# Three-pass node projections, statistics on ScalarE, and a new order of early loads and evictions in a graph-attention and expert kernel

## The chip, the cores and the metric

The kernel runs on one core of a Trainium2 chip. The metric is device microseconds of one execution. A core has five engines with their own instruction queues: TensorE (PE in the rows; its weight loads are PEld), VectorE (DVE), ScalarE (ACT), GpSimd (POOL), and SyncE (SP), which here only issues DMAs. Engines meet through semaphores: an instruction waits until a counter has reached a number, and raises another when it is done.

## The reference

625 nodes with 512 features pass through one graph-attention layer over 20,000 edges and one mixture-of-experts layer with 8 experts, each with a residual. Cut to what matters:

```python
h = nodes @ W + b_w                       # nodes = layernorm(x), 625x512; W 512x512
s_dst = h @ a[:512]; s_src = h @ a[512:]
e = leaky_relu(s_dst[dst] + s_src[src] + b_a, 0.2)
w = exp(e); alpha = w / segment_sum(w, dst)[dst]
x = x + segment_sum(alpha[:, None] * h[src], dst)
# second layer, on layernorm(x): softmax router, one expert a token
h1 = relu(xt @ W1[e] + b1[e]); y = G * (h1 @ W2[e] + b2[e])
x = x + y
```

## The kernel before

**Tiling.** The 625 nodes are five blocks (NB = 5) of 125 rows (BP). W is four row blocks of 128 and two column halves of 256 (HALF). The extended weight tile `wg` has 20 more columns in front of half 0 (router logits and attention scores times W), so a projection of half 0 has 276 columns and one of half 1 has 256. `project(i)` computes one block and half, in the order of HALVES: (0,1), (1,1), (0,0), (1,0), (2,0), (3,0), (4,0), (2,1), (3,1), (4,1). Each is four float32 matmuls, and each of those shows in the trace as two MATMUL records. `evict_h(i)` on DVE takes the result out of PSUM, scales it by the row's inverse deviation and adds the bias. There are three banks for the results, so `project(i)` waits for eviction i-3.

**Edges.** The edges are sorted by destination and cut into 160 chunks of 125, in 16 batches of 10. For batch q, DVE writes one-hot rows into a ring of nine batches (`onehots(q)`, two instructions). PE multiplies the two sides (`count_batch(q)`) and so counts edges between node pairs, in seven banks of 100 destinations. Banks 3 to 5 are the banks of the projections, and the first count in one of them waits for all ten evictions (`opens_bank`). Bank 2 holds, before, the sum of a range check (`test_windows` on PE); the first count in it waits for `bad_flag`, which DVE sets with a one-element copy (line 848) when that sum is there. That first count stands in `count_batch(4)`: its chunk 48 is a 126x109 and a 126x5 matmul, and the 126x5 opens bank 2.

**Around them.** For each block, statistics (`block_stats` on DVE), centring (`centre` on ACT), four transposes (`turn_x` on PE) and a copy out of PSUM (`copy_xnT` on ACT) make the transposed input of the projections. GpSimd turns a variance into an inverse deviation (`inv_std`). `leaky(k)` on DVE and `exp_leaky` on ACT make the edge weights of all pairs, `weigh` multiplies them with the counts, and `aggregate` on PE multiplies the result with h. The first block's aggregation stands in the middle of `count_batch(15)`.

**Order.** Nothing is scheduled by a tool: the order on each engine is the order of the calls in its block of the program, and the tables at the top (EVICT_AT, SMALL_AFTER, STATS_AT) say after which batch of one-hots DVE does what. SP's DMAs leave in program order. `keep_busy` on PE issues matmuls of ones that nothing reads.

Of the kernel before, what the change touches and what calls it, by code (L numbers as in the profile page):

```python
# [5 lines left out]
F32 = mybir.dt.float32  # L6
# [76 lines left out]
def gnn_ffn(nc, x, src, dst, w_gnn, b_w, a, b_a, w_r, b_r, w1, b1, w2, b2, out):  # L83
    ctx = ExitStack()
    with ctx:
# [18 lines left out]
        xnT = sb("xnT", [128, KB, N])  # L104
# [27 lines left out]
        w2_sb = sb("w2_sb", [128, WBUF, KB, D])  # L132

# [43 lines left out]
        mean0 = sb("mean0", [BP, 1])  # L177
# [81 lines left out]
        mean0_ready = sem("mean0_ready")  # L259
# [97 lines left out]
        def _(sp):  # L357
# [58 lines left out]
        def _(pool):  # L416
# [8 lines left out]
            nc.gpsimd.memset(ones_f[:, :], 1.0).then_inc(ones_made, 1)  # L425
# [28 lines left out]
            for b in range(3, NB):  # L454
                inv_std(b)
# [21 lines left out]
            def inv_std2(b):  # L477

                if b == SQUARED:
                    pool.wait_ge(squares2_ready, 1)  # L480
                    link(nc.gpsimd.tensor_scalar(vare[:, 1, b:b + 1], rows[:, b, VAR:VAR + 1], 1.0 / D, EPS, ALU.mult, ALU.add))
                else:
                    pool.wait_ge(var_ready, NB + b + (b < SQUARED))
# [58 lines left out]
        def _(act):  # L542
# [7 lines left out]
            def mean_of_first():  # L550
                act.wait_ge(x_loaded[0], 16)
                nc.scalar.activation(xn[:, 0, :], rows[:, 0, 0:D], ACT.Copy, scale=1.0 / D,
                                     accum_out=mean0[:, :]).then_inc(mean0_ready, 1)

            def centre(b):

                if b == 0:
                    act.wait_ge(mean0_ready, 1)
                else:
                    act.wait_ge(mean_ready, b + 1)  # L560
                nc.scalar.activation(xn[:, b, :], rows[:, b, 0:D], ACT.Identity, bias=mean0[:, :] if b == 0 else mv[:, b, 0:1],
                                     scale=-1.0).then_inc(xn_ready, 1)

            def copy_xnT(b):

# [25 lines left out]
            mean_of_first()  # L591
# [33 lines left out]
            copy_xnT(4)  # L625
# [109 lines left out]
        def _(dve):  # L735
# [18 lines left out]
            def block_stats(b):  # L754
                dve.wait_ge(x_loaded[b], 32 if b == NB - 1 else 16)
# [348 lines left out]
        def _(pe):  # L1104
# [8 lines left out]
            keep_busy(BUSY_START, pb[0])  # L1113
            pe.wait_ge(consts_made, IDENTITY)
# [71 lines left out]
            def project(i):  # L1186
# [330 lines left out]
```

## Time and profile before

| | us |
|---|---|
| median of 3 runs | 142.67 |
| lowest and highest | 142.31, 143.85 |
| profiled execution, its own time | 143.81 |
| its span (first to last instruction) | 142.0 |

The profile is of one execution, which has its own time; 1.81 us of it lie outside the span. In the rows, "start us, us" are an instruction group's start in the span and how long it took from the first start to the last end; a square bracket gives the engine's idle time before it and what ended that. Matmul records overlap, so the step from one start to the next is shorter than the time of one. "By form" rows give busy time in total and the mean of one in ns.

### The profile page before, as it was taken

How to read it: one execution, taken by the hardware profiler on the slowest of the kernel's cores; microseconds unless marked ns; L12 is line 12 of the kernel's file. 1: busy time of each engine (PE TensorE's matmuls, PEld its weight loads, DVE VectorE, ACT ScalarE, POOL GpSimd, SP SyncE). 2: the span in 40 equal slices, each digit the busy share in tenths (PEclk: the TensorE clock that was granted, in tenths of full speed). 3: DMA queues.
4: the chain of work that ended last, by engine and by line, in shares of the span. 5: the costliest groups of instructions: out<-in, count | busy, mean ns of one | idle time of the engine just before them, and what ended most of it. 6: DMA issues, size and time to landing. Idle time of an engine off the chain costs nothing.

```text
span 142.0 us, 2548 instructions
## 1 busy us (share of the span) xinstructions
PE 133.2 (94%) x917; PEld 115.3 (81%) x917; DVE 110.3 (78%) x257; ACT 57.2 (40%) x118; POOL 42.5 (30%) x65
## 2 busy tenths in 40 slices
PE   7999999999999999999998999899999999999910
PEld 7889738888989988788887799698989898998700
DVE  0986999899999308799898579799999988849420
ACT  2744829221389200331725133273737364543000
POOL 7320709000006000239771600006144271802220
PEclk9999999999999999999999999999999999999996
DMA  4999999999940003921212132999998999210011
GB/s 120 286 337 362 253 282 391 387 387 385 386 182 9 5 0 74 420 102 41 60 50 73 38 102 88 319 369 396 268 376 256 370 301 339 89 65 28 5 35 54
DMA packets 15542, 28.72 MB, mean 202 GB/s; under 512 B 2526, under 2 KB 3754, under 8 KB 15398
## 3 DMA queue, kind: packets, MB, share of 16 engines
q1 hardware_dynamic: 13118, 25.83, 53.8%
q0 software_dynamic: 1760, 2.58, 5.9%
q8 instruction: 9, 0.15, 0.4%
q10 hardware_dynamic: 648, 0.10, 0.4%
q14 instruction: 7, 0.06, 0.1%
HBM read 23.81 MB, written 5.51 MB: 206 GB/s over the span
## 4 chain that ended last, share of the span: by engine, by line
PE 63%; DVE 20%; DMA 7%; issue 5%; POOL 1%; DVEq 0%; POOLq 0%
PE pair L1441 15%; PE pair L1199 10%; PE pair L1247 7%; PE pair L1462 5%; PE pair L1464 5%; PE pair L1463 5%; DMA xs_dram<-rows,slot_i 5%; PE pair L1109 4%; PE pair L1276 3%; PE pair L1169 2%; DVE wexp_xsT L822 2%; PE pair L1420 2%; DMA ring_xs<-xs_dram 2%; PE pair L1129 2%; DVE ring_xs L802 2%
## 5 line engine op out<-in xcount | busy, mean ns | idle before, releaser
L1441 PEld LDWEIGHTS pair<-wexp_xsT,w_sb 128*128 128x128 f32 x256 | 29.7, 192 | 0.7 <-DVE wexp_xsT L1053 0.2
L1441 PE MATMUL pair<-wexp_xsT,w_sb 128*128 128x128 f32 x256 | 30.0, 276 | 0.0
L505 POOL DMA_INDIRECT out_dram<-ring_xs x8 | 15.7, 1966 | 41.3 <-DVE ring_xs L1045 41.3
L1276 PE MATMUL pair<-hx,wt_fill 125*125 125x265 f32 (+1 forms) x100 | 23.1, 387 | 0.0
L802 DVE TENSOR_TENSOR ring_xs<-iota_b,key_d 125x1260 bf16<-125x1260 bf16 (+3 forms) x32 | 22.4, 751 | 0.4 <-ACT key_d L598 0.4
L1276 PEld LDWEIGHTS pair<-hx,wt_fill 125*125 125x125 f32 x100 | 18.4, 188 | 2.9
L973 DVE TENSOR_TENSOR w_lo<-w_sb,w_hi 128x2048 fp32r<-128x2048 f32 x8 | 18.3, 2287 | 2.6 <-ACT w_hi L650 2.6
L1199 PE MATMUL pair<-wg,xnT 128*125 128x256 f32 (+1 forms) x80 | 20.1, 402 | 0.0
L650 ACT CAST w_hi<-w_sb 128x2048 fp32r<-128x2048 f32 x8 | 15.1, 1898 | 12.1 <-PE pair L1464 12.1
L1199 PEld LDWEIGHTS pair<-wg,xnT 128*125 128x125 f32 x80 | 15.1, 196 | 2.6
L1462 PE MATMUL pair<-w_hi,h_hi 128*128 128x512 f32 x32 | 13.4, 418 | 0.0
L1247 PEld LDWEIGHTS pair<-ring_xs 125*126 125x126 bf16 x194 | 12.4, 138 | 0.9 <-DVE hx L835 0.2
L1464 PE MATMUL pair<-w_hi,h_lo 128*128 128x512 f32 x32 | 12.6, 395 | 0.0
L1247 PE MATMUL pair<-ring_xs 125*126 125x114 bf16 (+22 forms) x194 | 12.5, 221 | 0.1
L1463 PE MATMUL pair<-w_lo,h_hi 128*128 128x512 f32 x32 | 12.6, 393 | 0.0
L669 ACT ACTIVATE xn<-rows,shift 125x512 f32<-125x512 f32 x5 | 4.1, 814 | 19.7 <-POOL shift L486 19.7
L812 DVE SCALAR_TENSOR_TENSOR wt_fill<-wexp_xsT,pair 125x500 f32<-125x500 f32 x7 | 4.4, 671 | 6.3 <-PE pair L1247 6.3
L1045 DVE SCALAR_TENSOR_TENSOR ring_xs<-pair,ring_xs 128x512 f32<-128x512 f32 x8 | 6.0, 748 | 3.3 <-PE pair L1464 3.3
L447 POOL TENSOR_TENSOR rstd<-vare,minus_half 125x1 f32<-125x1 f32 x5 | 4.5, 898 | 12.9 <-DVE vare L759 12.9
L496 POOL DMA_INDIRECT xs_dram<-rows,slot_i x5 | 6.5, 1291 | 5.8 <-DVE slot_i L967 3.1
L720 ACT ACTIVATE wexp_xsT<-pair,b1T 128x128 f32<-128x128 f32 x16 | 5.8, 365 | 4.7 <-PE pair L1441 4.7
L484 POOL TENSOR_TENSOR rows<-vare,minus_half 125x1 f32<-125x1 f32 x5 | 2.9, 575 | 14.9 <-DVE vare L925 14.8
(159 smaller groups left out, 202.6 us busy)
## 6 DMA issues: line engine op xcount, KB each, us to landing
w_sb<-in_L_ffn_W_dram SPq DMA_DIRECT2D x16, 1024.0 KB, 12.7
xs_dram<-wt_fill SPq DMA_DIRECT2D x1, 2068.0 KB, 13.8
ring_xs<-xs_dram SPq DMA_DIRECT2D x8, 258.5 KB, 4.7
ring_xs<-in_L_ffn_b_dram SPq DMA_DIRECT2D x1, 2048.0 KB, 8.7
rows<-in_x_dram SPq DMA_DIRECT2D x4, 256.0 KB, 6.0
wg<-in_L_gnn_W_dram SPq DMA_DIRECT2D x2, 512.0 KB, 6.3
wt_fill<-in_L_gnn_b_w_dram SPq DMA_DIRECT2D x1, 256.0 KB, 6.8
rows<-in_x_dram SPq DMA_DIRECT2D x1, 224.0 KB
```

Source lines behind the costliest of these rows:

```text
L496: pool.indirect_dma_start(out=xs_dram, out_offset=bass.IndirectOffsetOnAxis(ap=slot_i[:, b:b + 1].bitcast(U32), axis=0), in_=rows[:, b, :] ...
L505: pool.indirect_dma_start(out=out, out_offset=bass.IndirectOffsetOnAxis(ap=xs[:, e, TOK:TOK + 1].bitcast(U32), axis=0), in_=xs[:, e, 0:D], ...
L650: nc.scalar.copy(w2_hi[e % 2][:, :, :], w2_sb[:, e % WBUF, :, :]).then_inc(w2_hi_made, 1)
L802: ins = nc.vector.tensor_tensor(to[:, :, c0:c0 + w].rearrange("p c (w t) -> p c w t", t=2), iota_b[0:CH, i0:i0 + w].rearrange("p (w t) -> ...
L973: nc.vector.tensor_tensor(w2_lo[:, e % WBUF, :, :], w2_sb[:, e % WBUF, :, :], w2_hi[e % 2][:, :, :].bitcast(F32), ALU.subtract).then_inc(w ...
L1199: last = nc.tensor.matmul(h_bank[i % 3][0:BP, 0:at.stop - at.start], xnT[:, k, b * BP:(b + 1) * BP], wg[:, k, at], start=(k == 0), stop=(k ...
L1247: ins = nc.tensor.matmul(count_bank[g][0:SW, c0 - g * GW:c1 - g * GW], ring[0:CH, s, 0:SW], ring[0:CH, s, SW + c0 - lo:SW + c1 - lo], star ...
L1276: return nc.tensor.matmul(to, wt[:, k, b * BP:(b + 1) * BP], hx[:, k, at], start=(k == 0), stop=(k == NB - 1))
L1441: last = nc.tensor.matmul(to, w1_sb[:, e % WBUF, k, f * 128:(f + 1) * 128], xsT[:, e % 2, k, :], start=(k == 0), stop=(k == KB - 1))
L1462: nc.tensor.matmul(to, hi, w_hi, start=(f == 0), stop=False)
L1463: nc.tensor.matmul(to, hi, w2_lo[:, e % WBUF, f, :], start=False, stop=False)
L1464: last = nc.tensor.matmul(to, h1_lo[:, e % 2, f, :], w_hi, start=False, stop=(f == KB - 1))
```

## The change

It does five things. (1) The tile of ones is set by DVE instead of GpSimd; PE's fillers are 7, then 3 more that wait for block 0 of x. (2) SP loads block 1 of x behind W's first loaded half (half 1); expert 3's two weight tiles are loaded after the counting, behind b2, since their buffers now hold parts of W. (3) Blocks 2 to 4 (FULL = 2) are projected in three float32r passes, high times high, high times low, low times high; ACT makes the high parts (`high_w`, `high_wx`, `copy_xnT`), DVE the low ones (`low_w`, `low_wx`, `low_xnT`). (4) The mean of blocks 2 to 4 and the sum of their squares are taken on ACT (`mean_of`, `squares_of`) and finished on GpSimd, instead of `block_stats` on DVE. (5) Evictions 2 to 6 stand one batch earlier on DVE, evictions 7 to 9 and `leaky` behind batch 13 instead of 14; `test_windows` stands behind `count_batch(3)` on PE, and the flag copy behind batch 10 instead of 7 on DVE.

```diff
-BUSY_START = 9
-EVICT_AT = {3: (0, 1), 8: (2,), 9: (3,), 10: (4,), 11: (5,), 12: (6,)}
-SMALL_AFTER = 7
-STATS_AT = {1: 2, 2: 3, 4: 4}
+BUSY_START = 7
+BUSY_LOADED = 3
+EVICT_AT = {3: (0, 1), 7: (2,), 8: (3,), 9: (4,), 10: (5,), 11: (6,)}
+SMALL_AFTER = 10
+FULL = 2
+LOW_X = (4, 7, 8)
+LOW_W = 5
...
             load_x(0)
-            load_x(1)
             for t in (1, 0):
+                if t == 0:
+                    load_x(1)
...
-            for e in range(WBUF):
+            for e in range(WBUF - 1):
                 load_weights(0, e)
             sp.wait_ge(wt_done, NG)
             sp.dma_start(b2_bc, b2.partition_broadcast(128)).then_inc(b2_loaded, 16)
+            load_weights(0, WBUF - 1)
...
+            def high_w():
+                act.wait_ge(wg_loaded[0], 16)
+                act.wait_ge(wg_loaded[1], 16)
+                nc.scalar.copy(wg_hi[0][:, :, H0:HW0], wg[:, :, H0:HW0]).then_inc(wg_hi_made, 1)
+                nc.scalar.copy(wg_hi[1][:, :, :], wg[:, :, HW0:HXW]).then_inc(wg_hi_made, 1)
...
+            def low_w():
+                dve.wait_ge(wg_hi_made, 2)
+                nc.vector.tensor_tensor(wg_lo[0][:, :, H0:HW0], wg[:, :, H0:HW0], wg_hi[0][:, :, H0:HW0].bitcast(F32),
+                                        ALU.subtract).then_inc(wg_lo_made, 1)
+                nc.vector.tensor_tensor(wg_lo[1][:, :, :], wg[:, :, HW0:HXW], wg_hi[1][:, :, :].bitcast(F32),
+                                        ALU.subtract).then_inc(wg_lo_made, 1)
...
+                nc.vector.scalar_tensor_tensor(xnT_lo[:, :, at], turn_bank[b % 2][:, 0:KB * BP].rearrange("p (k n) -> p k n", k=KB),
+                                               -1.0, xnT_hi[:, :, at].bitcast(F32), ALU.mult, ALU.subtract).then_inc(xnT_lo_made, 1)
...
+                if b >= FULL:
+                    pe.wait_ge(xnT_lo_made, b - FULL + 1)
+                    pe.wait_ge(wg_lo_made, t + 1)
+                    if not t:
+                        pe.wait_ge(wx_lo_made, 1)
                 for k in range(KB):
...
+                        nc.tensor.matmul(to, xnT_hi[:, k, n], wg_hi[t][:, k, :], start=(k == 0), stop=False)
+                        nc.tensor.matmul(to, xnT_hi[:, k, n], wg_lo[t][:, k, :], start=False, stop=False)
+                        last = nc.tensor.matmul(to, xnT_lo[:, k, n], wg_hi[t][:, k, :], start=False, stop=(k == KB - 1))
...
             turn_x(4)
-            test_windows()
             project(3)
             project(4)
             count_batch(3)
+            test_windows()
             project(5)
```

On DVE, from one-hot batch 5 to batch 7, this stands before (L756, L757 and L759 are `block_stats`, the ring_xs rows one-hots, the hx rows evictions, flags the flag copy):

```order
L756 BN_STATS stats<-rows 125x6
L757 BN_AGGR mv<-stats 125x2
L759 TENSOR_SCALAR vare<-mv 125x1
L802 TENSOR_TENSOR ring_xs<-iota_b,key_d 125x10x126
L802 TENSOR_TENSOR ring_xs<-iota_b,key_d 125x10x114
L802 TENSOR_TENSOR ring_xs<-iota_b,key_d 125x10x126
L802 TENSOR_TENSOR ring_xs<-iota_b,key_d 125x10x114
L802 TENSOR_TENSOR ring_xs<-iota_b,key_d 125x10x126
L802 TENSOR_TENSOR ring_xs<-iota_b,key_d 125x10x114
L848 CAST flags<-pair 1x1
```

and this at the same place now:

```order
L863 SCALAR_TENSOR_TENSOR xnT_lo<-pair,xnT_hi 128x4x125
L876 TENSOR_TENSOR ring_xs<-iota_b,key_d 125x10x126
L876 TENSOR_TENSOR ring_xs<-iota_b,key_d 125x10x114
L848 TENSOR_TENSOR wg_lo<-wg,wg_hi_51 128x4x256
L850 TENSOR_TENSOR wg_lo_53<-wg,wg_hi_52 128x1024
L876 TENSOR_TENSOR ring_xs<-iota_b,key_d 125x10x126
L876 TENSOR_TENSOR ring_xs<-iota_b,key_d 125x10x114
L876 TENSOR_TENSOR ring_xs<-iota_b,key_d 125x10x126
L876 TENSOR_TENSOR ring_xs<-iota_b,key_d 125x10x114
L863 SCALAR_TENSOR_TENSOR xnT_lo<-pair,xnT_hi 128x4x125
L856 TENSOR_TENSOR wg_lo<-wg,wg_hi_51 128x4x20
L909 SCALAR_TENSOR_TENSOR hx<-pair,rstd,wt_fill 125x276
```

The statistics of block 4 and the flag copy are gone from here, and the low parts of W, of its 20 columns and of blocks 2 and 3 have come in, with eviction 2.

Later on DVE, from one-hot batch 10 to the first `leaky` (wexp_xsT), before and now:

```order
L802 TENSOR_TENSOR ring_xs<-iota_b,key_d 125x10x126
L802 TENSOR_TENSOR ring_xs<-iota_b,key_d 125x10x114
L835 SCALAR_TENSOR_TENSOR hx<-pair,rstd,wt_fill 125x276
L802 TENSOR_TENSOR ring_xs<-iota_b,key_d 125x10x126
L802 TENSOR_TENSOR ring_xs<-iota_b,key_d 125x10x114
L835 SCALAR_TENSOR_TENSOR hx<-pair,rstd,wt_fill 125x276
L802 TENSOR_TENSOR ring_xs<-iota_b,key_d 125x10x126
L802 TENSOR_TENSOR ring_xs<-iota_b,key_d 125x10x106
L835 SCALAR_TENSOR_TENSOR hx<-pair,rstd,wt_fill 125x276
```

```order
L876 TENSOR_TENSOR ring_xs<-iota_b,key_d 125x10x126
L876 TENSOR_TENSOR ring_xs<-iota_b,key_d 125x10x114
L909 SCALAR_TENSOR_TENSOR hx<-pair,rstd,wt_fill 125x276
L929 CAST flags<-pair 1x1
L876 TENSOR_TENSOR ring_xs<-iota_b,key_d 125x10x126
L876 TENSOR_TENSOR ring_xs<-iota_b,key_d 125x10x114
L909 SCALAR_TENSOR_TENSOR hx<-pair,rstd,wt_fill 125x276
L876 TENSOR_TENSOR ring_xs<-iota_b,key_d 125x10x126
L876 TENSOR_TENSOR ring_xs<-iota_b,key_d 125x10x106
L876 TENSOR_TENSOR ring_xs<-iota_b,key_d 125x10x126
L876 TENSOR_TENSOR ring_xs<-iota_b,key_d 125x10x106
L896 SCALAR_TENSOR_TENSOR wexp_xsT<-pair,hx,diag_tile 125x625 x2
```

Before, the evictions shown are 4, 5 and 6; now they are 5 and 6, and the flag copy stands behind eviction 5.

On PE, from the end of `count_batch(2)` to `count_batch(4)`, before (L1207 is `test_windows`) and now (L1304 is `test_windows`; the three lines of `project(4)` repeat for each of its four row blocks, of which the first is shown, and then the first of `project(5)`):

```order
L1199 MATMUL pair<-wg,xnT 125x276 x4
L1129 MATMUL pair<-ident,xn 128x125 x4
L1207 MATMUL pair<-bad,ones_f 1x1 x6
L1199 MATMUL pair<-wg,xnT 125x276 x8
L1247 MATMUL pair<-ring_xs 126x106 x10
L1199 MATMUL pair<-wg,xnT 125x276 x4
L1247 MATMUL pair<-ring_xs 126x114 x8
L1247 MATMUL pair<-ring_xs 126x109
L1247 MATMUL pair<-ring_xs 126x5
```

```order
L1291 MATMUL pair<-wg,xnT 125x276 x4
L1214 MATMUL pair<-ident,xn 128x125 x4
L1291 MATMUL pair<-wg,xnT 125x276 x4
L1295 MATMUL pair<-wg_hi_51,xnT_hi 125x276
L1296 MATMUL pair<-wg_lo,xnT_hi 125x276
L1297 MATMUL pair<-wg_hi_51,xnT_lo 125x276
...
L1344 MATMUL pair<-ring_xs 126x106 x10
L1304 MATMUL pair<-bad,ones_f 1x1 x6
L1295 MATMUL pair<-wg_hi_51,xnT_hi 125x276
L1296 MATMUL pair<-wg_lo,xnT_hi 125x276
L1297 MATMUL pair<-wg_hi_51,xnT_lo 125x276
```

`project(4)` is now 12 matmuls in place of four, and `test_windows` has moved from before `project(3)` to behind `count_batch(3)`.

## Rows read from the trace of the kernel before

**Rows 1.** The page: GB/s moved by DMA, in 40 equal slices of the span.

```profile
GB/s 120 286 337 362 253 282 391 387 387 385 386 182 9 5 0 74 420 102 41 60 50 73 38 102 88 319 369 396 268 376 256 370 301 339 89 65 28 5 35 54
```

**Rows 2.** The chain that ended last, 42 to 49 us (start us, us, what).

```profile
42.56 0.40 DVE hx L835
43.01 5.80 PE pair L1247 x98
```

**Rows 3.** Timeline of DVE.

```profile
6.42 0.69 DVE L756 BATCH_NORM_STATS2 stats<-rows 125x6 f32<-125x512 f32 x1 [0.21 <-DMA rows<-in_x_dram]
...
8.35 2.62 DVE L802 TENSOR_TENSOR ring_xs<-iota_b,key_d 125x1260 bf16<-125x1260 bf16 x4 [0.41 <-ACT key_d L598]
...
12.33 0.19 DVE L770 SCALAR_TENSOR_TENSOR cat<-pair,wr_sb 128x32 f32<-128x32 f32 x1 [1.08 <-issue]
...
13.23 0.69 DVE L756 BATCH_NORM_STATS2 stats<-rows 125x6 f32<-125x512 f32 x1
...
14.24 1.43 DVE L802 TENSOR_TENSOR ring_xs<-iota_b,key_d 125x1260 bf16<-125x1260 bf16 x2
...
25.78 0.15 DVE L848 CAST flags<-pair 1x1 int32<-1x1 f32 x1 [0.42 <-PE pair L1207]
...
30.84 0.49 DVE L835 SCALAR_TENSOR_TENSOR hx<-pair,rstd,wt_fill 125x276 f32<-125x276 f32 x1
...
34.79 0.50 DVE L835 SCALAR_TENSOR_TENSOR hx<-pair,rstd,wt_fill 125x276 f32<-125x276 f32 x1 [0.32 <-PE pair L1199]
...
37.81 2.42 DVE L822 SCALAR_TENSOR_TENSOR wexp_xsT<-pair,hx,diag_tile 125x625 f32<-125x625 f32 x3
```

**Rows 4.** Timeline of PE.

```profile
1.04 4.21 PE L1109 MATMUL pair<-ones_f 128*128 128x128 f32 x18 [1.04 <-POOL ones_f L425]
5.34 1.10 PE L1121 MATMUL pair<-ident,key_f 80*125 80x80 f32 x4
...
8.43 2.58 PE L1199 MATMUL pair<-wg,xnT 128*125 128x256 f32 x8
...
12.09 1.07 PE L1158 MATMUL pair<-ident,wg 128*128 128x128 f32 x8
...
22.86 2.09 PE L1199 MATMUL pair<-wg,xnT 128*125 128x276 f32 x8
...
32.65 2.10 PE L1199 MATMUL pair<-wg,xnT 128*125 128x276 f32 x8
...
36.74 5.36 PE L1199 MATMUL pair<-wg,xnT 128*125 128x256 f32 x24
41.94 6.88 PE L1247 MATMUL pair<-ring_xs 125*126 125x114 bf16 x113
48.67 4.64 PE L1276 MATMUL pair<-hx,wt_fill 125*125 125x265 f32 x20
```

**Rows 5.** Groups by form, whole run: busy us, mean ns of one.

```profile
L973 DVE TENSOR_TENSOR w_lo<-w_sb,w_hi 128x2048 fp32r<-128x2048 f32 x8 | 18.3, 2287 | 2.6 <-ACT w_hi L650 2.6
L650 ACT CAST w_hi<-w_sb 128x2048 fp32r<-128x2048 f32 x8 | 15.1, 1898 | 12.1 <-PE pair L1464 12.1
...
L812 DVE SCALAR_TENSOR_TENSOR wt_fill<-wexp_xsT,pair 125x500 f32<-125x500 f32 x7 | 4.4, 671 | 6.3 <-PE pair L1247 6.3
L1391 PEld LDWEIGHTS pair<-hot_near,xn_hi 125*128 125x128 f32 x12 | 2.3, 188 | 0.5 <-issue 0.4
```

**Rows 6.** Timeline of PE, float32r matmuls of 256 columns.

```profile
74.20 0.28 PE L1393 MATMUL pair<-hot_near,xn_lo 125*128 125x256 f32 x1
74.32 0.28 PE L1391 MATMUL pair<-hot_near,xn_hi 125*128 125x256 f32 x1
```

**Rows 7.** Timeline of ACT.

```profile
4.16 0.63 ACT L552 ACTIVATE xn<-rows 125x512 f32<-125x512 f32 x1
...
4.92 0.72 ACT L561 ACTIVATE xn<-rows,mean 125x512 f32<-125x512 f32 x1
...
20.50 0.57 ACT L589 COPY wt_fill<-pair 11x512 f32<-11x512 f32 x1 [2.61 <-PE pair L1169]
```

More of the change, by code:

```diff
@@ L132, in gnn_ffn @@
         w2_sb = sb("w2_sb", [128, WBUF, KB, D])
+        xnT_hi = over("xnT", KB * FULL * BP, "xnT_hi", [128, KB, N - FULL * BP])
+        xnT_lo = over("wt_fill", ROW + 3, "xnT_lo", [128, KB, N - FULL * BP])
+        slot3 = (WBUF - 1) * KB * D
+        wg_hi = [over("w2_sb", slot3, "wg_hi0", [128, KB, HW0]), over("w1_sb", slot3, "wg_hi1", [128, KB, HALF])]
+        wg_lo = [ctx.enter_context(nc.sbuf_tensor("wg_lo0", [128, KB, HW0], F32R)),
+                 over("w1_sb", slot3 + KB * HALF, "wg_lo1", [128, KB, HALF])]
         ring_xs = sb("ring_xs", [128, RING * OHW // 2])
@@ L258, in gnn_ffn @@
         mean_ready = sem("mean_ready")
-        mean0_ready = sem("mean0_ready")
+        mean_a_ready = sem("mean_a_ready")
+        squares_ready = sem("squares_ready")
+        wg_hi_made = sem("wg_hi_made")
+        wg_lo_made = sem("wg_lo_made")
+        wx_hi_made = sem("wx_hi_made")
+        wx_lo_made = sem("wx_lo_made")
+        xnT_lo_made = sem("xnT_lo_made")
         var_ready = sem("var_ready")
@@ L444, in inv_std @@
             def inv_std(b):
-                pool.wait_ge(var_ready, b + 1)
+                if b < FULL:
+                    pool.wait_ge(var_ready, b + 1)
+                else:
+                    pool.wait_ge(squares_ready, b - FULL + 1)
+                    link(nc.gpsimd.tensor_scalar(vare[:, 0, b:b + 1], square_sum[:, b:b + 1], 1.0 / D, EPS, ALU.mult, ALU.add))
                 nc.gpsimd.tensor_tensor(rstd1[:, b:b + 1], vare[:, 0, b:b + 1], minus_half[:, :], ALU.pow).then_inc(rstd_ready, 1)
-            for b in range(3):
+            for b in range(FULL):
                 inv_std(b)
@@ L453, in _ @@
             nc.gpsimd.tensor_scalar(ba_part[:, 1:2], ba_bc[:, :], SLOPE, None, ALU.mult).then_inc(ba_parts_made, 1)
-            for b in range(3, NB):
+            for b in range(FULL, NB):
                 inv_std(b)
@@ L548, in _, with mean_of @@
             nc.scalar.activation(warm[:, :], ones_f[0:BP, 0:1], ACT.Exp)
[L550 to L553, printed above, removed]
+            def mean_of(b):
+                if b == NB - 1:
+                    act.wait_ge(x_loaded[b], 32)
+                else:
+                    act.wait_ge(x_loaded[b], 16)
+                nc.scalar.activation(xn[:, b, :], rows[:, b, 0:D], ACT.Copy, scale=1.0 / D,
+                                     accum_out=mean_a[:, b:b + 1]).then_inc(mean_a_ready, 1)
@@ L555, in centre @@
             def centre(b):
-                if b == 0:
-                    act.wait_ge(mean0_ready, 1)
-                else:
-                    act.wait_ge(mean_ready, b + 1)
-                nc.scalar.activation(xn[:, b, :], rows[:, b, 0:D], ACT.Identity, bias=mean0[:, :] if b == 0 else mv[:, b, 0:1],
-                                     scale=-1.0).then_inc(xn_ready, 1)
+                if b == 1:
+                    act.wait_ge(mean_ready, b + 1)
+                else:
+                    act.wait_ge(mean_a_ready, max(b, 1))
@@ L564, in copy_xnT, with squares_of @@
+                nc.scalar.activation(xn[:, b, :], rows[:, b, 0:D], ACT.Identity,
+                                     bias=mv[:, b, 0:1] if b == 1 else mean_a[:, b:b + 1], scale=-1.0).then_inc(xn_ready, 1)
+            def squares_of(b):
+                act.wait_ge(xn_ready, b + 1)
+                nc.scalar.activation(hx[:, b, H0:HXW], xn[:, b, :], ACT.Square,
+                                     accum_out=square_sum[:, b:b + 1]).then_inc(squares_ready, 1)
             def copy_xnT(b):
                 act.wait_ge(xn_turned, b + 1)
-                nc.scalar.activation(xnT[:, :, b * BP:(b + 1) * BP],
-                                     turn_bank[b % 2][:, 0:KB * BP].rearrange("p (k n) -> p k n", k=KB), ACT.Copy,
+                to = xnT[:, :, b * BP:(b + 1) * BP] if b < FULL else xnT_hi[:, :, (b - FULL) * BP:(b - FULL + 1) * BP]
+                nc.scalar.activation(to, turn_bank[b % 2][:, 0:KB * BP].rearrange("p (k n) -> p k n", k=KB), ACT.Copy,
@@ L569, in copy_xnT, with high_wx @@
                                      scale=-1.0).then_inc(xnT_ready, 1)
+            def high_w():
[3 more added lines that the diff above has]
+                nc.scalar.copy(wg_hi[1][:, :, :], wg[:, :, HW0:HXW]).then_inc(wg_hi_made, 1)
+            def high_wx():
+                act.wait_ge(wx_copied, 1)
+                act.wait_ge(wr_centred, 1)
+                nc.scalar.copy(wg_hi[0][:, :, 0:H0], wg[:, :, 0:H0]).then_inc(wx_hi_made, 1)
@@ L604, in _ @@
             copy_w_turn(1)
+            mean_of(2)
             centre(2)
@@ L608, in _ @@
             copy_xnT(2)
+            high_w()
+            fill_bias()
+            mean_of(3)
             centre(3)
-            fill_bias()
             copy_wx()
@@ L616, in _ @@
             nc.scalar.copy(b1T[:, :], b1_ps).then_inc(b1_copied, 1)
+            high_wx()
+            mean_of(4)
             centre(4)
+            squares_of(2)
+            squares_of(3)
+            copy_xnT(4)
             act.wait_ge(key_d_made, 1)
@@ L779, in build_columns @@
                 nc.vector.tensor_reduce(cat_s[:, :], cat_b[:, :, :].rearrange("p k c -> p c k"), AX_X, ALU.add).then_inc(cat_b_made, 1)
+            nc.vector.memset(ones_f[:, :], 1.0).then_inc(ones_made, 1)
             make_keys()
             block_stats(0)
-            block_stats(1)
             dve.wait_ge(keys_copied, 1)
@@ L841, in _ @@
                     build_columns()
-                if q in STATS_AT:
-                    block_stats(STATS_AT[q])
+                if q == LOW_X[0]:
+                    low_xnT(2)
+                if q == LOW_W:
+                    low_w()
+                if q == LOW_X[1]:
+                    low_xnT(3)
+                    low_wx()
+                if q == LOW_X[2]:
+                    low_xnT(4)
                 for i in EVICT_AT.get(q, ()):
```

43 lines of the change are left out of this document (30 added, 13 removed).

## The prediction

> **What bounds the kernel now.** I read the chain that ended last first, then the timelines of DVE and PE over the first 55 us, since the change touches nothing behind the first aggregation except one pair of weight loads. PE has no idle time in it from its first matmul until `project(6)` ends at 34.75 (the rows have no bracket, and of the groups between them none has); DVE waits 0.32 us for that and evicts at 34.79 [rows 3, 4]. So this stretch is PE's, with DVE 0.3 us behind. From there PE goes on with `repeat_sdst`, projections 7 to 9 and the counts; it waits once more, for eviction 9, which starts at 42.56, and the last 98 of the 113 count records begin at 43.01 [rows 2, 4]. The first 15 are done by about 42.8 (0.058 us each), so this wait is only 0.2 us. At 48.67 the first aggregation starts [rows 4], and all behind it follows from that. I therefore price the change by one number: when the first aggregation starts.
>
> **The start.** PE's fillers are 18 records at 0.213 us from 1.04 [rows 4]; the ones from DVE instead of GpSimd can save 0.1 us at most. Now 14 records end near 4.2, block 0 is there at 4.16, when ACT starts on it [rows 7], and six records behind a fresh weight load end near 5.7. The keys start at 5.7 instead of 5.34 [rows 4]: +0.35. TensorE's clock column reads full from the start, but the durations say otherwise: eight records of 128 columns take 1.07 us at 12.09, which is 0.12 a record with the last one's tail, where the fillers take 0.23 [rows 4]. So PE ran at the lower level (1.2 GHz) first and at 2.4 GHz by 12 us; the eight records of `project(0)`, 2.58 us from 8.43 [rows 4], hold the step: at 0.427 a record of 256 columns before and 0.216 after it, some three records are slow, so it lies near 9.8. If it rises at the same moment again, more work lies at the higher level, and of the 0.35 us +0.2 is left at the sum of the router weights, for which DVE waits 1.08 us until 12.33 [rows 3].
>
> Block 1 of x now queues behind 512 KB of W. At some 330 GB/s (slices 2 to 4) [rows 1] that is 1.6 us more: 8.0 instead of 6.4 [rows 3]. DVE takes its statistics (1.0) behind the keys, and the one-hots start near 9.0 instead of 8.35 [rows 3]. This is hidden: two batches and the column copies (2.9) bring DVE to 11.9, and it still waits, until 12.5. W's half 1 comes sooner, but the fillers in front of `project(0)` run to 8.43 before and later now, so this buys nothing.
>
> **DVE up to the flag.** Removed: three `block_stats` of 1.0 (13.23 to 14.24), so 3.0, and the wait of 0.42 before the flag copy [rows 3], which now lies later. Added: two subtractions of 1,024 columns, half of the 2.29 us that 2,048 take, so 2.3; three low parts of 500 columns from PSUM at 0.59 a step (0.67 with its tail), so 1.8; 0.15 for 80 columns [rows 5]. That is 4.2. One eviction more (0.42) stands before batch 10 ends. With the start's +0.2, batch 10, which ends at 30.84 [rows 3], ends at 30.84 + 0.2 + 4.2 - 3.0 - 0.4 + 0.4 = 32.2. Bounds of the added 4.2: 3.5 if the column copies overlap better than the rows, 6.5 if the strided reading of `wg` costs the two large ones twice. I take 4.2, for the rows are the same operation in the same types.
>
> **ACT and GpSimd.** ACT gains two casts of 1,024 columns, half of 1.9 each [rows 5], three means at 0.76 and three sums of squares at about 0.8 [rows 7]: 6.2 us, where it has gaps. One place shows: casts, bias, mean and centre of block 3 end near 20.9, while the products in front of `turn_x(3)` end at 20.5 [rows 7], 20.7 with the start; PE waits 0.2. The squares of block 4 end near 29.3 and GpSimd's power behind them near 31; eviction 6 wants them at 34, so 3 us are spare. GpSimd's other work behind it is not wanted before 43.
>
> **PE up to the flag.** `project(2)` starts 0.4 later than its 22.86 [rows 4]. A float32r pass of 256 columns steps by 0.12 [rows 6]; 276 columns by this make 0.126, and 12 passes 1.5, against 1.9 for eight float32 records (2.09 with the tail) [rows 4]. `project(4)` needs the low 20 columns, which DVE has at 26.1, and PE comes at 27.7: no wait. It saves 0.4, `project(5)` 0.4; `test_windows` only moves. `count_batch(4)` starts at 31.75, and its chunk 48 reaches bank 2 at 32.3. **Here the change makes a new wait**: bank 2 opens on `bad_flag`, and DVE now copies the flag behind batch 10 and eviction 5: 32.2 + 0.42 + 0.15 gives 32.75. PE stands 0.45 us, with three counts and `project(6)` queued behind it, and DVE's own eviction 6 waits for these. Counts 0.2, projection 1.5, tail 0.25: eviction 6 starts at 34.7 instead of 34.79. So this whole stretch gains 0.1: DVE's added work is paid with what the passes save.
>
> **From eviction 6 to the aggregation.** `project(7)` followed eviction 6 by 1.95 us (36.74 less 34.79) [rows 3, 4]; DVE's one-hots do not stand between. Now 36.65. Projections 7 to 9 are 36 passes of 0.118, so 4.25 against 5.2 (36.74 to 41.94): they end at 40.9. 15 counts, to 41.8. Eviction 9 stands behind two `leaky` (0.78 each) [rows 3], evictions 7 and 8, and a third `leaky`, in reach at 41.0 and done at 41.5: the old 0.2 us wait is gone too. 98 counts take 5.66 (43.01 to 48.67): the first aggregation starts at 47.45, 1.2 us sooner. DVE's lateness is covered here: two `leaky`, batches 14 and 15 and two `weigh` end near 46.8, 0.6 us before PE needs them. If that cover were gone, each microsecond of DVE would cost one.
>
> **Loads.** Expert 3's 2 MB now leave behind b2, near 54, when the slices on both sides of b2's burst (420) move 0 to 102 GB/s [rows 1]; at that pace or a little under both end near 65, while the expert is wanted near 99. Some of its bytes meet the first row scatter, which nobody waits for alone. Priced at nothing, for it is over 10 us before the last scatter; without that cover it would cost the transfer's own 5 us at most.
>
> **The sum.** The span becomes 142.0 - 1.2 = 140.8, the profiled execution's 143.81 becomes 142.6. The median of the three runs lies 1.14 below that execution. If that is an offset, it becomes 141.45. It may be the clock: had it risen before the first transposes, near 6.2, the kernel before would be some 1.2 us faster (PE reaches the router sum near 10.9, and DVE's wait of 1.08 goes), but the changed one only 0.6, because its DVE then stands on block 1 of x (11.9). Against such a run the gain is 0.6, so 142.05. I take the middle, **141.7**.
>
> The Trainium skill (page "TensorE: Matmul & The Clock Gate", Part 1, the HAM clock gate) says that the moment of the rise varies from run to run, because the monitor is not restarted with the kernel. One profile can't show that; the 1.5 us between the shortest and the longest run would fit it.
>
> **Rivals.**
> A. The flag doesn't hold PE, since DVE's low parts are cheaper or overlap (end 3.5), and PE alone sets eviction 6 near 34.1: 1.8 us gained, 140.9. For it: only 0.45 us of wait. Against: each added piece has a row.
> B. Slower: the two subtractions of W on DVE. At twice the price (4.6) everything from batch 6 on comes 2.3 later, the flag at 35.0, and 1.2 gained becomes 1.1 lost: 143.8. It decides from 1.2 us more than I priced. For it: they read rows 532 columns apart. Against: the nearest row is the same subtraction, only contiguous [rows 5].
> C. The passes save nothing, because they go at the pace of a weight load, 188 ns each [rows 5], instead of 118. Then a projection is 2.3 us, projections 4 to 9 cost 2.6 more than before instead of 2.1 less, and the time is near 145.8. Against: in the placing of rows, stationary tiles change with each pass, and the steps are 0.12 [rows 6].
> D. The clock falls otherwise between the two kernels (later by 3 us in the changed one costs PE 1.5, of which DVE's wait hides little; earlier gives back 0.6): 140.7 to 143.3.
>
> **How the numbers follow.** A measurement of this kernel tells about 1% from no change, 1.4 us. My forecast (gain 0.6 to 1.3) 0.47; A 0.24; B 0.15; C 0.04; D 0.10. Faster by over 1% (under 141.2) takes A but for a little, a fifth of mine and a third of D: 0.34. Slower by over 1% (over 144.1) takes a third of B, C and a bit of D: 0.10. The rest, 0.56, is the same. The range leaves out the far ends of A, most of C and the far half of B: 140.4 to 143.4.
>
> **What would show it.** Right: PE's idle time of 0.3 to 0.6 us at chunk 48, ended by the flag copy; `project(4)` at 1.5 to 1.7 us; eviction 6 within 0.3 us of 34.7; no wait before the 98 counts; the aggregation near 47.4; the rest shifted as a whole. Wrong: DVE's subtractions over 1.4 us, one-hots ready only when PE has waited for them in batches 14 and 15, PE's low clock level past 10 us, or row scatters that land later behind their issue than before.

## The result and the profile after

| | before | after |
|---|---|---|
| median us (22 runs each) | 143.36 | 141.74 |
| lowest and highest | 141.65, 144.79 | 140.93, 143.07 |
| profiled execution, its own time | 143.81 | 141.28 |
| its span | 142.0 | 139.5 |

The changed kernel is faster: ratio 0.9945, 95% interval 0.9925 to 0.9965, some 0.8 us. (The ratios here and below leave out runs over 1.5% above the fastest of their kernel, here nine of the 22 before and one after, so they lie nearer to 1 than a ratio over all runs, whose means are 143.30 and 141.82.) The forecast time of 141.7 us was met, but "the same", no change that a measurement tells, was forecast as the likeliest (0.56), and the gain is told from no change without doubt. Also, 0.8 us is what is left of two things that work against each other, as the experiments show.

The timeline of PE, after, answers to [rows 4] (a start, a duration, the line, and in brackets the idle time before it and what ended it):

```profile
1.10 4.84 PE L1190 MATMUL pair<-ones_f 128*128 128x128 f32 x20 [1.10 <-DVE ones_f L833]
5.74 0.70 PE L1204 MATMUL pair<-ident,key_f 80*125 80x80 f32 x4
...
25.60 0.49 PE L1295 MATMUL pair<-wg_hi,xnT_hi 128*125 128x276 f32 x1
25.93 0.29 PE L1296 MATMUL pair<-wg_lo,xnT_hi 128*125 128x276 f32 x1
26.06 0.29 PE L1297 MATMUL pair<-wg_hi,xnT_lo 128*125 128x276 f32 x1
...
27.33 0.73 PE L1344 MATMUL pair<-ring_xs 125*126 125x106 bf16 x10
...
29.98 0.67 PE L1344 MATMUL pair<-ring_xs 125*126 125x114 bf16 x9
31.45 0.34 PE L1344 MATMUL pair<-ring_xs 125*126 125x5 bf16 x3 [0.81 <-DVE flags L929]
31.78 0.36 PE L1295 MATMUL pair<-wg_hi,xnT_hi 128*125 128x276 f32 x1
...
35.46 0.36 PE L1295 MATMUL pair<-wg_hi,xnT_hi 128*125 128x256 f32 x1
...
39.81 6.62 PE L1344 MATMUL pair<-ring_xs 125*126 125x114 bf16 x113
46.28 4.64 PE L1373 MATMUL pair<-hx,wt_fill 125*125 125x265 f32 x20
```

The reader is to see four things. The fillers run into the key transposes without a pause, and these take 0.70 us instead of 1.10. A pass of 276 columns steps by 0.13. At chunk 48 PE stands 0.81 us for the flag copy, the wait that was not there before. And the 113 counts now run through without the old wait for eviction 9, up to an aggregation that starts 2.39 us sooner (46.28 against 48.67 [rows 4]). From there to the end the spans are alike, 93.2 and 93.3 us.

The timeline of DVE, after, answers to [rows 3]:

```profile
8.38 2.62 DVE L876 TENSOR_TENSOR ring_xs<-iota_b,key_d 125x1260 bf16<-125x1260 bf16 x4
...
11.32 0.19 DVE L822 SCALAR_TENSOR_TENSOR cat<-pair,wr_sb 128x32 f32<-128x32 f32 x1
...
19.09 1.22 DVE L848 TENSOR_TENSOR wg_lo<-wg,wg_hi 128x1024 fp32r<-128x1024 f32 x1
20.23 1.22 DVE L850 TENSOR_TENSOR wg_lo<-wg,wg_hi 128x1024 fp32r<-128x1024 f32 x1
...
24.13 0.67 DVE L863 SCALAR_TENSOR_TENSOR xnT_lo<-pair,xnT_hi 128x500 fp32r<-128x500 f32 x1
24.72 0.23 DVE L856 TENSOR_TENSOR wg_lo<-wg,wg_hi 128x80 fp32r<-128x80 f32 x1
...
30.85 0.51 DVE L909 SCALAR_TENSOR_TENSOR hx<-pair,rstd,wt_fill 125x276 f32<-125x276 f32 x1
31.26 0.14 DVE L929 CAST flags<-pair 1x1 int32<-1x1 f32 x1
31.33 1.46 DVE L876 TENSOR_TENSOR ring_xs<-iota_b,key_d 125x1260 bf16<-125x1260 bf16 x2
33.57 0.51 DVE L909 SCALAR_TENSOR_TENSOR hx<-pair,rstd,wt_fill 125x276 f32<-125x276 f32 x1 [0.79 <-PE pair L1297]
```

The sum for the router is taken at 11.32 without a wait (12.33 after 1.08 of waiting before). From here to the flag copy no row of DVE has a bracket, and then DVE pays PE's wait back: eviction 6 stands 0.79 us for `project(6)`, which stood behind the flag. The chain that ended last says the same, after:

```profile
21.36 2.86 DVE ring_xs L876 x4
24.22 0.58 DVE xnT_lo L863
...
30.85 0.51 DVE hx L909
31.45 0.34 PE pair L1344 x3
```

Up to the flag the chain runs along DVE, then it goes to PE. Of the 2.39 us, 1.01 are there at the router sum, 0.21 come by eviction 6 (34.79 to 33.57, less 1.01), and 1.17 between eviction 6 and the aggregation.

### The profile page after: what moved, and what is told of

The parts are those of the page before. It is cut to its first block, busy times and chain, and to the rows that moved or that the text cites. A ratio compares the mean times of both kernels' runs of the same rounds, so it can differ in the third digit from the quotient of the medians.

```text
span 139.5 us, 2623 instructions
## 1 busy us (share of the span) xinstructions
PE 130.0 (93%) x943; PEld 114.5 (82%) x943; DVE 111.7 (80%) x255; ACT 63.1 (45%) x133; POOL 43.2 (31%) x67
## 4 chain that ended last, share of the span: by engine, by line
PE 53%; DVE 30%; DMA 7%; issue 6%; POOL 1%; DVEq 0%; POOLq 0%
PE pair L1538 15%; DVE ring_xs L876 8%; PE pair L1344 6%; PE pair L1559 5%; PE pair L1561 5%; PE pair L1560 5%; DMA xs_dram<-rows,slot_i 5%; PE pair L1190 4%; PE pair L1373 3%; PE pair L1517 2%; DMA ring_xs<-xs_dram 2%; DVE hx L909 2%; DVE rows L984 2%; PE pair L1295 2%; DVE stats L987 2%
## 5 line engine op out<-in xcount | busy, mean ns | idle before, releaser
L1344 PE MATMUL pair<-ring_xs 125*126 125x114 bf16 (+22 forms) x194 | 12.5, 221 | 0.8 <-DVE flags L929 0.8
L1291 PE MATMUL pair<-wg,xnT 128*125 128x256 f32 (+1 forms) x32 | 8.0, 393 | 0.0
L1295 PE MATMUL pair<-wg_hi,xnT_hi 128*125 128x276 f32 (+1 forms) x24 | 7.3, 304 | 0.0
L1559 PEld LDWEIGHTS pair<-w_hi,h_hi 128*128 128x128 f32 x32 | 6.0, 189 | 1.4 <-issue 0.5
L745 ACT COPY wexp_xsT<-pair 128x512 f32<-128x512 f32 x6 | 3.5, 587 | 8.1 <-PE pair L1517 8.1
```

Source lines behind the costliest of these rows:

```text
L1291: last = nc.tensor.matmul(to, xnT[:, k, b * BP:(b + 1) * BP], wg[:, k, at], start=(k == 0), stop=(k == KB - 1))
L1295: nc.tensor.matmul(to, xnT_hi[:, k, n], wg_hi[t][:, k, :], start=(k == 0), stop=False)
L1344: ins = nc.tensor.matmul(count_bank[g][0:SW, c0 - g * GW:c1 - g * GW], ring[0:CH, s, 0:SW], ring[0:CH, s, SW + c0 - lo:SW + c1 - lo], star ...
L1559: nc.tensor.matmul(to, hi, w_hi, start=(f == 0), stop=False)
```

## The experiments

Each of these was timed several times beside the kernel before; four single runs follow at the end. Ratios are to the kernel before. "Aggregation" is the start of the first one in the one profile of each.

| run | what | median us (runs) | ratio, 95% | aggregation |
|---|---|---|---|---|
| (after) | all five parts | 141.74 (22) | 0.9945 [0.9925, 0.9965] | 46.28 |
| E1 | part 1 alone | 142.85 (12) | 1.0002 [0.9965, 1.0038] | 47.21 |
| E2 | all but part 1 | 141.99 (12) | 0.9944 [0.9901, 0.9986] | 47.88 |
| E3 | flag copy behind batch 9 | 140.42 (6) | 0.9835 [0.9778, 0.9892] | 45.71 |
| E4 | float32 projections | 142.93 (12) | 1.0015 [0.9978, 1.0053] | 47.86 |
| E5 | old places of evictions | 141.76 (12) | 0.9945 [0.9919, 0.9972] | 47.26 |
| E6 | low parts of W on GpSimd | 143.53 (12) | 1.0066 [1.0032, 1.0099] | 47.88 |
| E7 | block 1 loaded first | 141.12 (6) | 0.9899 [0.9841, 0.9956] | 46.71 |
| E8 | the kernel before again | 142.66 (8) | 1.0006 [0.9956, 1.0057] | 47.08 |
| E9 | E3 and E7 | 140.75 (6) | 0.9834 [0.9782, 0.9886] | 45.47 |
| E10 | E3 and E5 | 141.63 (12) | 0.9889 [0.9850, 0.9928] | 46.66 |
| E11 | E3 and E4 | 142.32 (12) | 0.9958 [0.9921, 0.9996] | 46.60 |
| E12 | 0.7 us more on DVE | 142.24 (12) | 0.9964 [0.9922, 1.0005] | 47.95 |

My theory: DVE's order up to the flag copy sets when PE goes on at chunk 48, so the flag takes back part of what the passes give. The rivals: the fillers and the clock made the gain; or the earlier evictions did; or the passes alone, with the flag's wait covered.

**E3, the flag one batch sooner.** The range check's sum has long been there; only the place of the copy on DVE changes.

```diff
-SMALL_AFTER = 10
+SMALL_AFTER = 9
```

> The changed kernel with the flag copy behind batch 9 instead of 10 on DVE. Path theory (PE stands 0.8 us on the flag, and eviction 6 and all behind it follow PE): the wait at chunk 48 is gone, eviction 6 starts near 32.8 instead of 33.6 in the same clock state, the first aggregation near 45.6 instead of 46.3, 0.6 to 0.8 us less than the changed kernel: 141.0. Rival (DVE's one-hots set eviction 6 and the weighing sets the aggregation): under 0.2 us less.

Measured: 1.1% less than the changed kernel, about 1.3 us between the medians; by the two intervals the difference lies between some 0.5 and 1.7%. Its timeline of PE:

```profile
30.37 0.81 PE L1344 MATMUL pair<-ring_xs 125*126 125x114 bf16 x12
31.03 0.37 PE L1295 MATMUL pair<-wg_hi,xnT_hi 128*125 128x276 f32 x1
...
39.11 6.75 PE L1344 MATMUL pair<-ring_xs 125*126 125x114 bf16 x113
45.71 2.66 PE L1373 MATMUL pair<-hx,wt_fill 125*125 125x265 f32 x11
```

and of DVE:

```profile
30.07 0.14 DVE L929 CAST flags<-pair 1x1 int32<-1x1 f32 x1
```

Nine and three counts are one group of twelve: no wait. This profile's one-hots start at 9.02, not 8.38; in the changed kernel's order the flag would then stand near 31.9, 22.88 us behind them, PE would wait some 1.05 us, and the aggregation, 37.90 us behind the first one-hots there (46.28 less 8.38), would start at 46.92 instead of 45.71. By this estimate from the two profiles the flag costs 1.2 us, and the 0.81 lies on the low side. With the flag sooner, a late start of DVE hardly reaches PE: in E9's profile the one-hots start at 7.83, 1.19 sooner than in E3's, and the aggregation at 45.47, only 0.24 sooner.

**E12, more work on DVE ahead of the flag.** A statistics instruction that nobody reads, ahead of a one-hot batch:

```diff
+                if q == 6:
+                    nc.vector.bn_stats(stats[:, 0, :], xn[:, 0, :])
```

> The changed kernel with one more operation on DVE, statistics of 512 columns that nobody reads (0.70 us by the block_stats rows), behind batch 6; the flag copy stays behind batch 10. Path theory (all of DVE's work in front of the flag lies on the path): 0.7 us more than the changed kernel, 142.4, PE's wait at chunk 48 longer by 0.7. Rival (PE's own work or the run's clock sets the time): under 0.2 us more.

Its timeline of PE at chunk 48:

```profile
32.96 0.34 PE L1346 MATMUL pair<-ring_xs 125*126 125x5 bf16 x3 [1.46 <-DVE flags L931]
```

One-hots started at 9.32 here, 0.94 later than in the changed kernel's profile, so the flag was due at 31.26 + 0.94 + 0.70 = 32.90, and is at 32.76. In the profile DVE's time passes to the flag one for one. It passes on to the aggregation too: in the profiles that have the passes, all of DVE's work, the flag behind batch 10 and no wait for the router sum, the aggregation stands 37.90 (changed kernel), 37.95 (E5) and 37.87 us (E7, whose one-hots start at 8.84) behind the first one-hots, and 38.63 in E12, which is 0.73 more for 0.70 of added work. The median is 0.5 us higher; the ratios (0.9964 and 0.9945) have intervals that overlap, so the times alone decide neither for the theory (0.7 us) nor for its rival (under 0.2).

**E4 and E11, the passes.** float32 matmuls of the same tiles, the low parts still made (so DVE's work stays):

```diff
-  nc.tensor.matmul(to, xnT_hi[:, k, n], wg_hi[t][:, k, :], start=(k == 0), stop=False)
-  nc.tensor.matmul(to, xnT_hi[:, k, n], wg_lo[t][:, k, :], start=False, stop=False)
-  last = nc.tensor.matmul(to, xnT_lo[:, k, n], wg_hi[t][:, k, :], ...)
+  last = nc.tensor.matmul(to, xnT_hi[:, k, n].bitcast(F32), wg[:, k, at], ...)
```

> The changed kernel with float32 matmuls for blocks 2 to 4 again; the parts are still split on ACT and DVE, the low ones (zero for x, since its high part keeps full precision here) are used by nobody. Path theory: projections 4 and 5 use up the 0.8 us that PE stood on the flag, projection 6 costs 0.4 us and projections 7 to 9 0.95: the first aggregation 1.3 us later, 143.0, so that the passes are the whole gain. Rival (DVE decides throughout): up to 0.3 us more than the changed kernel.

> The changed kernel with the flag copy behind batch 9 and float32 matmuls for blocks 2 to 4 (the split parts are still made and used by nobody, and x's low parts are zero). Theory (with no wait for the flag all six projections count): 2.0 us more than with the flag behind batch 9 alone, 142.4, and no better than float32 with the flag behind batch 10 (142.9) by more than 0.5. Rival (the passes are worth only what projections 7 to 9 give): 1.0 us more, 141.4.

E4's timeline of PE:

```profile
26.12 2.02 PE L1295 MATMUL pair<-wg,xnT_hi 128*125 128x276 f32 x8
...
30.97 1.16 PE L1343 MATMUL pair<-ring_xs 125*126 125x114 bf16 x12
...
36.20 5.36 PE L1295 MATMUL pair<-wg,xnT_hi 128*125 128x256 f32 x24
41.39 6.62 PE L1343 MATMUL pair<-ring_xs 125*126 125x114 bf16 x113
```

Without the passes, but with their work on ACT and DVE, the whole gain is gone (1.0015). Projections 7 to 9 take 5.19 us (36.20 to 41.39) instead of 4.35 (35.46 to 39.81). The slower PE comes later to chunk 48, and waits less there: the twelve counts take 1.16, which is 0.35 over E3's 0.81, where the changed kernel's take 1.81 (29.98 to 31.79), 1.0 over it. With the flag out of the way the passes are worth more, by ratios whose intervals don't settle it: 1.2% between E11 and E3 (1.24% to E9, which was timed beside E11), 1.8 us, against 1.0 between E4 and the changed kernel.

**E5 and E10, the evictions one batch sooner.** Undone:

```diff
-EVICT_AT = {3: (0, 1), 7: (2,), 8: (3,), 9: (4,), 10: (5,), 11: (6,)}
+EVICT_AT = {3: (0, 1), 8: (2,), 9: (3,), 10: (4,), 11: (5,), 12: (6,)}
...
-                if q == 13:
+                if q == 14:
```

> The changed kernel with part (5)'s evictions undone on DVE: evictions 2 to 6 one batch later again, and leaky with evictions 7 to 9 behind batch 14; the flag copy stays behind batch 10. Path theory: the flag comes 0.3 us sooner, but eviction 6 starts 0.9 us later than in the changed kernel, and PE waits for eviction 9 again: the first aggregation 1.3 to 1.5 us later, 143.1. Rival (only the flag and the passes matter, DVE's order behind them is covered): within 0.3 us of the changed kernel or 0.3 us less.

> The changed kernel with the flag copy behind batch 9 and the evictions and leaky one batch later again. Theory (the earlier evictions bought nothing in the changed kernel because they held back the flag; without that cover they count): eviction 6 behind batch 12 on DVE, 0.9 to 1.2 us later than with the flag behind batch 9 alone: 141.4. Rival (the eviction order buys nothing anywhere): 140.4 within 0.2 us.

E5 missed by its whole size: the same ratio as the changed kernel. One eviction less stands ahead of the flag, which comes 22.44 us behind the first one-hots (31.75 less 9.31) instead of 22.88; eviction 6 comes 0.45 later behind them (25.64 instead of 25.19), and the aggregation at the same distance (37.95 and 37.90). With the flag at batch 9 they do count: 0.8 us by the ratios (0.9889 against 0.9834), whose intervals overlap, and 0.9 between the medians of E10 and E9, which were timed side by side. E10's timeline of PE says where, at the repeated scores:

```profile
33.44 1.09 PE L1313 MATMUL pair<-diag_tile,ones_f 125*125 125x125 f32 x8
35.32 0.69 PE L1313 MATMUL pair<-diag_tile,ones_f 125*125 125x12 f32 x4 [0.79 <-ACT diag_tile L682]
```

The tile ACT makes there comes from eviction 6, which stands at 34.35.

**E7 and E9, the load of block 1.** `load_x(1)` directly behind `load_x(0)`, ahead of W, as before the change; the rest of part 2 stays.

> The changed kernel with the load order undone: block 1 of x in front of W's first half. Theory that DVE's start on block 1 comes through the flag onto the path: DVE's one-hots start at 8.2 in each run instead of 8.4 to 9.0, 0.2 to 0.6 us less, 141.3, and a narrower spread. Rival (W's half lands later, project(0) and the router sum with it, and DVE waits for that instead): the same within 0.2 us, or up to 0.4 us more where the clock rose early.

> The changed kernel with two edits: the flag copy behind batch 9, and block 1 of x in front of W's first half again. Theory (with the flag sooner PE alone sets eviction 6, and DVE's start is covered): the same as the flag behind batch 9 alone, 140.4 within 0.3 us. Rival (the load order is worth something by itself, as the 141.1 with block 1 first let one think): 0.3 to 0.6 us less, 140.0.

E7 is at 0.9899, between the changed kernel and E3, with intervals that overlap both; E9 is at 0.9834, where E3 is at 0.9835. The later load costs some half a per cent by the ratios, which the intervals don't tell from nothing, and with the flag at batch 9 no cost shows. E7's one profile doesn't show the theory's early start: its one-hots start at 8.84, behind keys that came late. Whether DVE stands on block 1 differs from profile to profile. In the changed kernel's, DVE waits for the keys and not for block 1:

```profile
6.96 0.49 DVE L838 TENSOR_TENSOR key_d<-keyT,shift 125x320 bf16<-125x320 f32 x1 [0.82 <-ACT keyT L638]
7.37 0.69 DVE L808 BATCH_NORM_STATS2 stats<-rows 125x6 f32<-125x512 f32 x1
```

and in E3's it waits for block 1 (1.13 us in E5's, 0.91 in E12's):

```profile
8.00 0.69 DVE L808 BATCH_NORM_STATS2 stats<-rows 125x6 f32<-125x512 f32 x1 [0.72 <-DMA rows<-in_x_dram]
```

**E6, W's low parts on GpSimd.** The two `tensor_tensor` of `low_w` on GpSimd, ahead of the inverse deviations of blocks 2 to 4.

> The changed kernel with W's two low parts made by GpSimd, between the inverse deviations of blocks 1 and 2, instead of by DVE; the flag copy stays behind batch 10. Path theory (DVE's added work comes onto the path through the flag): the flag 2.2 us sooner, no wait at chunk 48, as good as the flag behind batch 9: 140.4, 1.3 us less than the changed kernel. Rival (GpSimd's 2.5 us each, by the xn_lo rows of the kernel before, or its sharing of memory ports with DVE, delay project(4) or the one-hots): 141.5 to 142.

A miss, and no test of the flag, since it slowed DVE. Its timeline of GpSimd and then of DVE:

```profile
17.17 2.37 POOL L477 TENSOR_TENSOR wg_lo<-wg,wg_hi 128x1024 fp32r<-128x1024 f32 x1 [3.46 <-ACT wg_hi L612]
19.50 2.93 POOL L479 TENSOR_TENSOR wg_lo<-wg,wg_hi 128x1024 fp32r<-128x1024 f32 x1
```

```profile
17.66 8.14 DVE L873 TENSOR_TENSOR ring_xs<-iota_b,key_d 125x1260 bf16<-125x1260 bf16 x6
```

These six one-hots took 8.14 us; in the changed kernel four take 2.86 (the chain above), so six some 4.3. Two of the six hold the whole loss, the one that met each subtraction:

```profile
17.66 2.54 DVE L873 TENSOR_TENSOR ring_xs<-iota_b,key_d 125x1260 bf16<-125x1260 bf16 x1
20.13 2.90 DVE L873 TENSOR_TENSOR ring_xs<-iota_b,key_d 125x1140 bf16<-125x1140 bf16 x1
22.95 2.85 DVE L873 TENSOR_TENSOR ring_xs<-iota_b,key_d 125x1260 bf16<-125x1260 bf16 x4
```

They end at 20.20 and 23.03, some 0.6 us behind the subtractions (19.54 and 22.43), and the four behind them run at their usual pace. DVE lost more than the 2.3 us it had been spared, and the flag wait was 1.47. The Trainium skill (page "SBUF — State Buffer", section "SBUF: two separate sides") says that DVE and GpSimd share a pair of ports, which one operation holds for its whole length while the other is blocked. The two long one-hots, 2.54 and 2.90 us, agree with it.

**E1, E2, E8 and O1 to O4, the fillers and the clock.** E1 puts part 1 alone into the kernel before, E2 takes it out of the changed one:

```diff
-BUSY_START = 9
+BUSY_START = 7
+BUSY_LOADED = 3
...
-            nc.gpsimd.memset(ones_f[:, :], 1.0).then_inc(ones_made, 1)
+            nc.vector.memset(ones_f[:, :], 1.0).then_inc(ones_made, 1)
...
+            pe.wait_ge(x_loaded[0], 16)
+            keep_busy(BUSY_LOADED, pb[0])
```

> The kernel before with part (1) of the change alone: ones from DVE, 7 fillers and 3 more behind block 0 of x. Path theory (the gain is the passes and the eviction order; the moment at which TensorE's clock rises is a matter of the run): the keys start 0.3 to 0.4 us later, a median within 0.3 us of the kernel before, and a rise anywhere between 6 and 10 us. Clock theory (PE without the pause in front of the key transposes gets the full clock sooner): the rise near 6 us in the profile, and 0.8 to 1.2 us less than before.

> The changed kernel with part (1) undone: ones from GpSimd, 9 fillers, none behind block 0. Path theory: within 0.3 us of the changed kernel, 141.5 to 142.0. Clock theory: the rise near 9.8 us again, DVE waits for the router sum again, 0.5 to 0.7 us more than the changed kernel, 142.3, and a wider spread of the runs.

> The kernel before once more, for its profile. If the moment of the clock's rise is a matter of the run alone, the rise can lie anywhere from 4 to 10 us; if the pause in front of the key transposes decides, it lies near 10 again. The first aggregation near 47.3 with a rise before 7 us, near 48.7 with one near 10.

> The kernel before, one profile. Theory (the old fillers leave a pause, and the rise comes sometimes near 10 us): in one or two of these four profiles the rise near 10, the first aggregation then near 48.7, else near 47.2. Rival (it is the run alone): all four under 7 us.

> As the run ahead of it: the kernel before, one profile more.

> The changed kernel with the old fillers, one profile. Theory: as for the kernel before, in one or two of the four the rise near 10 us, and then DVE waits about 1 us for the router sum; rival: under 7 us.

> As the run ahead of it: the changed kernel with the old fillers, one profile more.

The four single runs gave 142.57 and 144.13 (O1 and O2, the kernel before), 143.0 and 142.29 (O3 and O4, as E2), with aggregations at 47.49, 49.02, 47.46 and 47.27. In the mean the fillers are worth nothing (1.0002 in E1, 0.9944 without them in E2). But they move TensorE's step from 1.2 to 2.4 GHz, which I read from record durations, since the clock column of the page shows full speed throughout. The start of the timeline of PE, kernel before (O2):

```profile
1.04 4.21 PE L1109 MATMUL pair<-ones_f 128*128 128x128 f32 x18 [1.04 <-POOL ones_f L425]
5.42 1.10 PE L1121 MATMUL pair<-ident,key_f 80*125 80x80 f32 x4 [0.16 <-DVE key_f L751]
```

and with the new fillers alone (E1):

```profile
1.10 4.16 PE L1110 MATMUL pair<-ones_f 128*128 128x128 f32 x20 [1.10 <-DVE ones_f L781]
5.52 0.63 PE L1124 MATMUL pair<-ident,key_f 80*125 80x80 f32 x4 [0.26 <-DVE key_f L751]
```

Four key transposes take 1.10 us at the lower level and 0.63 at the higher. In 11 profiles with the new fillers the step lies between 4.4 and 6.8. In 7 with the old ones it lies twice at 4.4 and 4.5, and five times between 9.5 and 10.5. For the kernel before a late step makes the aggregation some 1.6 us later (47.1 to 47.5 against 48.7 and 49.0), and the profiled executions with one took 143.81 and 144.13, those with an early one 142.18 and 142.57. The theory that PE's pause ahead of the keys makes the step late fell: E8 has a pause of 0.72 us there and steps at 4.48. Why the old fillers have two cases stays open.

## Why the prediction was right and wrong

**The step that failed** is "A measurement of this kernel tells about 1% from no change, 1.4 us". With 22 runs it tells 0.2%, and the kernel before against itself (E8, 8 runs) 0.5%. My own gain of 0.6 to 1.3 us lay on the side of faster, and I counted four fifths of it as no change. That 141.7 was met is partly luck. It was a gain of 1.0 us from a median of 142.67; the 22 runs before have 143.36, so between the medians 1.6 us were gained, and the profiled execution took 141.28 where I had 142.6.

**A term that was mis-sized: "PE stands 0.45 us" for the flag.** It is there, at the place and by the instruction named, but it measured 0.81 in the profile, and taking it away gave about 1.3 us in E3. DVE's own sum held: from the router sum to the end of batch 10 I had 19.7 us (12.5 to 32.2), and it took 19.53 (11.32 to 30.85), with 1.22 instead of 1.15 for a subtraction of 1,024 columns. What was off is the start. I had DVE reach the router sum at 12.5 and PE move with it; in the profile the clock rose at 6.0, PE reached chunk 48 by 1.65 us sooner than I had it (30.65 against 32.3), and its release came only 1.3 sooner (31.45 against 32.75). And I called the late block 1 "hidden", since DVE stood before the router sum anyway. That holds for a late clock alone; with an early one there is no such wait (11.32, no bracket), and what DVE waits for block 1 (nothing in this profile, 0.72 us in E3's, 1.13 in E5's) is not covered.

**The clock.** My sum took it that the clock "rises at the same moment again"; it rose 3.8 us sooner, and the 1.01 us gained at the router sum fit that (the kernel before with an early rise has that sum at 11.15 in O1 and 10.93 in E8). The lead runs through unchanged: 1.18 us ahead of my 12.5 at the router sum, 1.13 ahead of 34.7 at eviction 6, 1.17 ahead of 47.45 at the aggregation, so these two signs missed by the start alone. My term for an early rise on both sides was a gain of 0.6. Like with like: early, 47.1 to 47.5 before against 46.28 after, 0.8 to 1.2; late, 48.7 and 49.0 against 47.3 to 47.9 with the old fillers, 0.8 to 1.7. The timed gain of 0.8 lies in the forecast 0.6 to 1.3.

**Right as put:** eviction 6 to the aggregation gains 1.1 to 1.2 (1.17); projections 7 to 9 in 4.25 (4.35); no wait in front of the 98 counts; the first stretch pays with DVE's added work what its passes save (0.21 left); the rest shifts as a whole. `project(4)` takes 1.73 from its first pass to the next count, a little over 1.5 to 1.7. Expert 3's late load costs nothing that the span behind the aggregation shows.

**Rivals.** B (subtractions at twice the price) and C (passes at the pace of weight loads) fell with the rows above. A (the flag doesn't hold PE) is not this kernel, but it is E3: 140.4, where A had 140.9. D, the clock, moved the profile but, by E1 and E2, not the ratio.

**Not tried:** part 4 alone, and the change without part 3, so what the passes' work on ACT and DVE costs stays open. The fastest version is E3 (E9 equals it): 140.4 us, ratio 0.9835, one number away from the changed kernel.

## What to carry to other kernels

When a change moves work onto an engine, look for the smallest instruction behind that work on which another engine stands: here a copy of one element held PE and took back two thirds of what the rest gave (1.1 of 1.65%), and one number moves it. An edit can be worth nothing beside a bottleneck and something without it: the earlier evictions gained some 0.8 us only when the flag no longer took it back, so undo parts once more after a bottleneck is gone. Before calling a forecast gain "no change", work out what the runs can tell.

## What the runs showed of the hardware

Float32 subtractions on GpSimd (2.37 and 2.93 us for 1,024 columns, 1.22 on DVE) each held up one bf16 one-hot on DVE until they ended (2.54 and 2.90 us, where one takes 0.75 to 0.8) and didn't slow the four behind them (E6). TensorE's step to the higher level came anywhere from 4.4 to 10.5 us in runs of the same program, and with fillers that were made sooner and joined the first real work more closely, never after 6.8 in 11 profiles.

The Trainium skill (page "TensorE: Matmul & The Clock Gate", Part 1, "What you observe") lets the moment of the step differ by half a microsecond either way from run to run. Here it differed by 2.4 us with the new fillers and by 6.1 with the old ones, and the measurement decides.
